# Window attention block with a routed feed-forward: block layouts of keys and values, dense probability tiles, the normalising step moved from the vector to the scalar engine, and another turn order

**Trace summary.** The page is one execution under the profiler, slowest core; times in us unless marked ns, Lnnn a source line. Parts: engine busy times, 40 slices in busy tenths (PEclk is TensorE's granted clock), DMA queues, the critical chain, the costliest instruction groups (busy, mean ns, idle before and its releaser), DMA issues.

```text
span 4800.6 us, 177112 instructions
## 1 busy us (share of the span) xinstructions
PE 4543.9 (95%) x66308; PEld 3402.3 (71%) x66308; DVE 3695.0 (77%) x9894; ACT 3135.6 (65%) x5758; POOL 2065.9 (43%) x2190
## 2 busy tenths in 40 slices
PE   5999999999999999999999999999999999999998
PEld 3777777777777777777777777777777776777776
DVE  6778777777777787777778777777777777777775
ACT  3666666666666666666666666666666666666665
POOL 2444444444444444444444444444444444444444
PEclk9999999999999999999999999999999999999999
DMA  2222222222222222222222222222222222222221
GB/s 63 67 65 58 57 67 62 58 58 68 61 58 58 68 61 58 68 63 58 62 68 58 56 64 63 60 58 59 66 62 58 57 65 65 56 58 63 66 57 36
DMA packets 337775, 292.02 MB, mean 61 GB/s; under 512 B 187115, under 2 KB 337643, under 8 KB 337740
## 3 DMA queue, kind: packets, MB, share of 16 engines
q1 hardware_dynamic: 334840, 289.92, 22.3%
q10 hardware_dynamic: 2900, 1.61, 0.1%
HBM read 40.92 MB, written 19.27 MB: 13 GB/s over the span
## 4 chain that ended last, share of the span: by engine, by line
PE 43%; SPq 30%; DVE 14%; issue 6%; DMA 6%; DVEq 0%; ACT 0%; POOL 0%; POOLq 0%; ACTq 0%
SPq L292 16%; PE mm L371 14%; SPq L287 12%; PE ps_s L427 10%; PE mm L488 8%; PE ps_o L451 7%; DVE xhat L759 4%; DMA x_in<-in_x 3%; DMA kd<-k 2%; PE ps_pt L436 2%; DVE that L759 2%; DVE prob L777 2%; SPq L282 1%; PE mm L382 1%; DVE st L750 1%
## 5 line engine op out<-in xcount | busy, mean ns | idle before, releaser
L488 PE MATMUL mm<-w2s,hT 128*64 128x96 f32 x24576 | 1138.3, 250 | 1.5 <-ACT hT L672 1.4
L488 PEld LDWEIGHTS mm<-w2s,hT 128*64 128x64 f32 x24576 | 1069.2, 139 | 89.8 <-issue 82.1
L672 ACT ACTIVATE hT<-mm,drop 128x392 f32<-128x392 f32 x1536 | 849.8, 587 | 421.8 <-PE mm L371 408.5
L1013 POOL TENSOR_TENSOR yb<-yb,b2s 128x384 f32<-128x384 f32 x512 | 580.1, 1133 | 1108.9 <-ACT yb L605 1108.7
L427 PE MATMUL ps_s<-kd,q 128*64 128x196 f32 x6144 | 644.7, 345 | 136.5 <-DMA kd<-k 121.5
L1021 POOL TENSOR_TENSOR yb<-yb,gate 128x384 f32<-128x384 f32 x512 | 518.9, 1014 | 587.4 <-DVE gate L890 557.3
L427 PEld LDWEIGHTS ps_s<-kd,q 128*64 128x64 f32 x6144 | 425.7, 139 | 281.0 <-issue 183.5
L605 ACT ACTIVATE yb<-mm 128x384 f32<-128x384 f32 x512 | 251.0, 490 | 543.9 <-PE mm L488 543.9
L371 PE MATMUL mm<-tT_high,w_high 97*128 97x392 f16 x1536 | 515.0, 335 | 7.1 <-DVE tT_low L856 1.8
L777 DVE SCALAR_TENSOR_TENSOR prob<-ps_s,score_scale,bias 128x392 f32<-128x392 f32 (+1 forms) x1024 | 485.7, 516 | 35.0 <-PE ps_s L427 34.9
L371 PE MATMUL mm<-tT_low,w_high 97*128 97x392 f16 x1536 | 505.8, 329 | 0.0
(11 more groups left out here) (123 smaller groups left out, 8271.8 us busy)
## 6 DMA issues: line engine op xcount, KB each, us to landing
vd<-v SPq DMA_DIRECT2D x512, 294.0 KB
kd<-k SPq DMA_DIRECT2D x512, 147.0 KB, 2.9
x_in<-in_x SPq DMA_DIRECT2D x384, 42.0 KB
xr<-in_x SPq DMA_DIRECT2D x384, 42.0 KB
out<-acc SPq DMA_DIRECT2D x384, 42.0 KB
x_in<-in_x SPq DMA_DIRECT2D x128, 21.0 KB
xr<-in_x SPq DMA_DIRECT2D x128, 21.0 KB
out<-acc SPq DMA_DIRECT2D x128, 21.0 KB
```

The source lines that it names most:

```text
L488: ins = nc.tensor.matmul(ps[lanes, t * C:(t + 1) * C], hT[:, e * EC + j, tokens], w2s[:, e * EC + j, :], start=(j == 0), stop=(j == EC - 1))
L672: nc.scalar.activation(hT[:, n, 0:T], mm[bank(f"up{n}")][:, 0:T], ACT.Gelu, scale=drop[:, 1:2]).then_inc(gelu_done, 1)
L1013: nc.gpsimd.tensor_tensor(yb[e][:, :, :], yb[e][:, :, :], b2s[:, e:e + 1, :].broadcast_to([LANES, TILES, C]), ALU.add).then_inc(biased_don ...
```

**Starting point.**

| | before |
|---|---|
| median of 3 runs | 4766.46 us (4762.11 to 4794.74) |
| the profiled execution | 4802.37 us, span 4800.6 us |
| PE busy | 4543.9 us (95%) |
| PE weight loads | 3402.3 us (71%) |
| DVE busy | 3695.0 us (77%) |
| ACT busy | 3135.6 us (65%) |
| POOL busy | 2065.9 us (43%) |
| DMA packets | 337775, of these 187115 under 512 B |
| SP queue held for POOL's sums, ahead of the store (L292) | 1370.5 us |
| chain that ended last, largest | PE 43%, SPq 30%, DVE 14%, issue 6%, DMA 6% |

**Reference program.**

```python
# _ln_c, _ln_t: (v - mean) / sqrt(var + eps) over the 96 channels
# attention of shifted 7 x 7 windows, N = 49 tokens, 12 heads of 32
x = jnp.roll(x, shift=(-3, -3), axis=(1, 2))
q, k, v = jnp.split(x @ w_qkv.T, 3, axis=-1)        # each cut into windows
dots = einsum('bhwid,bhwjd->bhwij', q, k) * scale + pos_emb[...] + mask
out = einsum('bhwij,bhwjd->bhwid', softmax(dots), v)
out = jnp.roll(out @ w_out.T + b_out, shift=(3, 3), axis=(1, 2))
# feed-forward: 4 experts, 96 -> 384 -> 96, the best 2 kept and weighed
probs = softmax(x @ gate_w + gate_b)
masked = probs * top2_mask; masked /= sum(masked) + 1e-9
h = gelu(x @ w1[e] + b1[e], exact)
y = h @ w2[e] + b2[e]
out = sum_e masked[e] * y[e]
# whole
x = x + attention(_ln_c(x))
x = x + ffn(_ln_t(x))
```

**Patch.**

- The kd tile is ordered [head][chunk][token] and vd [window parity][pair][head][...], so that every DMA piece is one run per partition on both sides (4,704 bytes for keys, 6,144 for values) where keys had three pieces of 1,568 and values four of 1,536. Values take partitions 0 to 97 in place of 0 to 48 and 64 to 112.
- The probability tiles have 49 columns per head, not 64; the transposes then have 98 rows of output, and the copies of them and the attention products use 98 partitions.
- Both normalising steps leave DVE. ACT computes Identity(scale * x + shift) with shift = -mean * rstd, which POOL makes with two more small operations. Waits are added on DVE so that statistics and x1 are not overwritten early.
- The turn orders of all engines and the ring are rewritten. In the SP queue the order was values(d+2), residual(d+2), x(d+4), keys(d+3), store(d); it becomes keys(d+3), residual(d+3), x(d+4), store(d), values(d+3).

```diff
-CLEARED_DVE, CLEARED_POOL = 11, 7
+CLEARED_DVE, CLEARED_POOL = 7, 7
...
-RING = (("up8", 0), ("q0", 3), ("k1", 3), ("down1", 0), ("k2", 3), ("out", 1), ("up9", 0), ("down2", 0), ("q1", 3),
-        ("q2", 3), ("v0", 3), ("up10", 0), ("up11", 0), ("v1", 3), ("v2", 3), ("T2", 1), ("v3", 3), ("down3", 0),
-        ("up0", 1), ("up1", 1), ("up2", 1), ("T1", 4), ("gate", 1), ("down0", 1), ("up3", 1), ("up4", 1), ("up5",
-        1), ("up6", 1), ("k0", 4), ("up7", 1))
+RING = (("up7", 0), ("up8", 0), ("q0", 3), ("k2", 3), ("out", 1), ("v0", 3), ("q1", 3), ("q2", 3), ("up9", 0),
+        ("down1", 0), ("up10", 0), ("v1", 3), ("up11", 0), ("down2", 0), ("T2", 1), ("down3", 0), ("up0", 1),
+        ("up1", 1), ("up2", 1), ("v2", 3), ("up3", 1), ("up4", 1), ("up5", 1), ("v3", 3), ("T1", 4), ("gate", 1),
+        ("down0", 1), ("k0", 4), ("k1", 4), ("up6", 1))
...
+        zero = sb("zero", [LANES, TILES])
...
+        shift1, shift2 = sb("shift1", [LANES, TILES]), sb("shift2", [LANES, TILES])
         xhat = sb("xhat", [LANES, TILES, C])
         xT = [sb(f"xT_{n}", [C, TW], F16) for n in ("high", "low")]
         q = sb("q", [128, CHUNKS, TW])
         k = sb("k", [128, CHUNKS, T])
-        kd = sb("kd", [128, CHUNKS, HC, T])
-        v = sb("v", [128, PAIRS, 2, HP, 2 * D])
-        vd = sb("vd", [128, NW, HP, 2 * D])
-        prob = [sb(f"prob{n}", [128, HEADS, SLOT]) for n in range(PAIRS)]
-        probT = [sb(f"probT{n}", [128, HP, 2, N]) for n in range(2)]
+        kd = sb("kd", [128, HC, CHUNKS, T])
+        v = sb("v", [128, 2, PAIRS, HP, 2 * D])
+        vd = sb("vd", [2 * N, 2, PAIRS, HP, 2 * D])
+        prob = [sb(f"prob{n}", [128, HEADS, N]) for n in range(PAIRS)]
+        probT = [sb(f"probT{n}", [2 * N, HP, 2, N]) for n in range(2)]
...
             def spread_keys():
                 for h in range(HC):
                     r = slice(h * D, h * D + D)
-                    sp.dma_start(kd[r, :, h, :], k[r, :, :]).then_inc(kd_done, 16)
+                    sp.dma_start(kd[r, h, :, :], k[r, :, :]).then_inc(kd_done, 16)
 
             def spread_values():
                 for odd in range(2):
                     for w2 in range(2):
-                        sp.dma_start(vd[SLOT * odd:SLOT * odd + N, w2:NW:2, :, :],
-                                     v[SLOT * w2:SLOT * w2 + N, :, odd, :, :]).then_inc(vd_done, 16)
+                        sp.dma_start(vd[N * odd:N * odd + N, w2, :, :, :].rearrange("p n h e -> p (n h e)"),
+                                     v[SLOT * w2:SLOT * w2 + N, odd, :, :, :].rearrange(
+                                         "p n h e -> p (n h e)")).then_inc(vd_done, 16)
...
             def turn(d):
-                if valid(d + 2):
-                    value_blocks(d + 2)
-                    load_residual(d + 2)
+                if valid(d + 3):
+                    key_blocks(d + 3)
+                    load_residual(d + 3)
                 if valid(d + 4):
                     load_x(d + 4)
-                if valid(d + 3):
-                    key_blocks(d + 3)
                 if valid(d):
                     store(d)
+                if valid(d + 3):
+                    value_blocks(d + 3)
...
-                        ins = nc.tensor.matmul(o, q[:, c, w * N:w * N + SLOT], kd[:, c, :, w * N:w * N + N],
+                        ins = nc.tensor.matmul(o, q[:, c, w * N:w * N + SLOT], kd[:, :, c, w * N:w * N + N],
...
-                    ins = nc.tensor.transpose(ps_pt[h // 4][:, (h % 4) * 128:(h % 4 + 1) * 128],
+                    ins = nc.tensor.transpose(ps_pt[h // 4][0:2 * N, (h % 4) * 128:(h % 4 + 1) * 128],
...
-                        ins = nc.tensor.matmul(o[r, h // 2, w2, :, :], vd[:, 2 * p + w2, h, :],
+                        ins = nc.tensor.matmul(o[r, h // 2, w2, :, :], vd[:, w2, p, h, :],
...
-                block = v[:, n, :, :, :].rearrange("p o h e -> p (o h e)")
+                block = v[:, :, n, :, :]
                 dst = bass.AP(tensor=block.tensor, offset=block.offset,
-                              ap=[block.ap[0], [2 * HP * D + D, 2], [2 * D, HP], [1, D]])
+                              ap=[block.ap[0], [PAIRS * 2 * HP * D + D, 2], [2 * D, HP], [1, D]])
...
-                    src = ps_pt[n][:, 0:heads * 128].rearrange("p (g s) -> p g s", s=SLOT)[:, :, 0:N]
+                    src = ps_pt[n][0:2 * N, 0:heads * 128].rearrange("p (g s) -> p g s", s=SLOT)[:, :, 0:N]
...
+            def normalise(dst, src, rs, shift, ready, done, s):
+                act.wait_ge(ready, s + 1)
+                for t in range(TILES):
+                    ins = nc.scalar.activation(dst[:, t, :], src[:, t, :], ACT.Identity, bias=shift[:, t:t + 1],
+                                               scale=rs[:, t:t + 1])
+                ins.then_inc(done, 1)
+
+            def second_normalise(s):
+                if not first(s):
+                    act.wait_ge(T2_filled, s)
+                normalise(that, x1, rs2, shift2, shifted2, that_done, s)
+
+            def first_normalise(s):
+                if not first(s):
+                    act.wait_ge(T1_filled, s)
+                normalise(xhat, x_in, rs1, shift1, shifted1, xhat_done, s)
...
-            def normalise(dst, src, mv, rs, rstd, done, s):
-                dve.wait_ge(rstd, s + 1)
-                for t in range(TILES):
-                    ins = nc.vector.tensor_scalar(dst[:, t, :], src[:, t, :], mv[:, t, 0:1], rs[:, t:t + 1],
-                                                  ALU.subtract, ALU.mult)
-                ins.then_inc(done, 1)
...
             def residual(i):
                 if not first(i):
                     dve.wait_ge(acc_done, (i - 1) * E + 1)
+                if not first(i):
+                    dve.wait_ge(that_done, i)
                 dve.wait_ge(xb_done, i + 1)
                 dve.wait_ge(out_filled, i + 1)
                 nc.vector.tensor_tensor(x1[:, :, :], mm[bank("out")][0:LANES, 0:TILES * C].rearrange(
                     "p (t c) -> p t c", c=C), xb[:, :, :], ALU.add).then_inc(x1_done, 1)
 
             def second_stats(s):
+                if not first(s):
+                    dve.wait_ge(that_done, s)
                 dve.wait_ge(x1_done, s + 1)
                 norm_stats(x1, st2, mv2, stats2, mean2, s)
 
             def first_stats(s):
+                if not first(s):
+                    dve.wait_ge(xhat_done, s)
                 dve.wait_ge(x_loaded, (s + 1) * 4 * 16)
                 norm_stats(x_in, st1, mv1, stats1, mean1, s)
...
-            def second_normalise(s):
-                if not first(s):
-                    dve.wait_ge(T2_filled, s)
-                normalise(that, x1, mv2, rs2, rstd2, that_done, s)
-
-            def first_normalise(s):
-                if not first(s):
-                    dve.wait_ge(T1_filled, s)
-                normalise(xhat, x_in, mv1, rs1, rstd1, xhat_done, s)
...
-            def root(mv, ve, rs, eps_col, aggregated, shifted, rstd, s):
+            def root(mv, ve, rs, shift, eps_col, aggregated, shifted, rstd, scaled, ready, s):
                 pool.wait_ge(aggregated, (s + 1) * TILES)
                 nc.gpsimd.tensor_tensor(ve[:, :], mv[:, :, 1], eps[:, eps_col, :], ALU.add).then_inc(shifted, 1)
                 pool.wait_ge(shifted, s + 1)
                 nc.gpsimd.tensor_tensor(rs[:, :], ve[:, :], minus_half[:, :], ALU.pow).then_inc(rstd, 1)
+                pool.wait_ge(rstd, s + 1)
+                nc.gpsimd.tensor_tensor(shift[:, :], mv[:, :, 0], rs[:, :], ALU.mult).then_inc(scaled, 1)
+                pool.wait_ge(scaled, s + 1)
+                nc.gpsimd.tensor_tensor(shift[:, :], zero[:, :], shift[:, :], ALU.subtract).then_inc(ready, 1)
...
```

More of the change, by code:

```diff
@@ L192, in metaformer_block @@
         rstd1 = sem("rstd1")
+        scaled1 = sem("scaled1")
+        shifted1 = sem("shifted1")
         xhat_done = sem("xhat_done")
@@ L228, in metaformer_block @@
         rstd2 = sem("rstd2")
+        scaled2 = sem("scaled2")
+        shifted2 = sem("shifted2")
         that_done = sem("that_done")
@@ L509, in turn @@
                 if valid(d):
+                    ffn_up(d, 7)
                     ffn_up(d, 8)
-                if valid(d + 1):
-                    attend(d + 1, 3)
                 if valid(d + 2):
                     turn_probs(d + 2, 0)
+                    scores(d + 2, 3)
                 if valid(d + 3):
                     queries(d + 3, 0)
[L517 to L520, removed]
                     keys(d + 3, 2)
@@ L523, in turn @@
                     out_project(d + 1)
+                if valid(d + 3):
+                    values(d + 3, 0)
+                    queries(d + 3, 1)
+                if valid(d + 2):
+                    turn_probs(d + 2, 1)
+                    attend(d + 2, 0)
+                if valid(d + 3):
+                    queries(d + 3, 2)
                 if valid(d):
                     ffn_up(d, 9)
-                    ffn_down(d, 2)
[L527 to L542, removed]
```

(143 more changed lines are left out.)

**Effect.** Change in run time: +11.6%.

The changed kernel takes 5322.76 us (median of 4 runs, 5321.1 to 5329.78) against 4780.6 us of the kernel before in the same session: 1.1156 times the time, 95% interval 1.1112 to 1.12. It is 11.6% slower. The forecast was 4690 us in a range of 4600 to 4800.

The account below looks back on a forecast made before the run. PE was taken to bound the kernel, with a floor near 35 us a turn. Terms of 1.0 us off, 0.2 off and 0.6 on gave 0.6 us net over 128 turns, about 77 us: 4690 us, range 4600 to 4800.

Parts of the forecast that it names:

- the wait for keys: PE's idle time ahead of the scores, 136.5 us in all, about 1 us a turn, expected to go almost whole.
- other waits: Term of the sum for PE's waits other than the one for keys: 0.2 us a turn off.
- banks freed late: ACT, working in order with more to do, frees PSUM banks later for PE: 0.6 us a turn on.
- PE is the bound, about 35 us of work a turn: PE is busy 34.98 us of a 36.70 us turn; products and columns stay, so the floor stays near 35 us.
- The best case stated, 220 us off: The most the change can win: about 1.7 us of PE idle time in each of 128 turns.
- Longer runs shorten the issue of the spreads: In the SP queue, issuing for 12.1 us of each turn, one run per partition shortens the issue; no separate size given.
- ACT's added work: 1,024 more instructions, under 3.3 us a turn, and two more table loads, 2.6 us; ACT is not the bound.
- The two extra table loads a turn: ACT's exponentials stand in three groups between gelus, before two: two more loads of 1283 ns, 2.6 us a turn.
- the 411 ns given as the most: Upper limit for each of ACT's 1,024 added instructions, taken from the mean of the probability copies.
- the 3.3 us given: Upper limit a turn for ACT's 1,024 added instructions at 411 ns at most.
- the 30.5 us given as the most: Upper limit of ACT's busy time in a turn, up from 24.6 us.
- The way to slower that the prediction named: Table loads and eight normalising instructions ahead of copies PE's banks need: 0.6 us a turn net loss; slower by over 1%: 0.17.

**Why the prediction was wrong.**

**The main cause.** The change made the kernel slower by 542 us because its turn orders bring the last attention products of one strip and the first of the next too close together, with one vd buffer between them. The value spread (the four DMA transfers that refill vd from v) may start only when the last pair of a strip is done, and the first pair of the next strip needs its landing. In the changed kernel that takes 11.6 us, from 2419.4 us (attention done) to 2431.0 us (landed), of which 8.57 us follow the start of the last of the four issues. PE's order holds only 8.4 us of other work in this stretch (2419.4 to 2427.8), so it waits 3.2 us in this turn and 450.6 us in the whole run. In the kernel before, the landing took as long (last landing at 2441.6 us, 11.9 us after the attention was done at 2429.65), but PE had 12.8 us of work up to the next attention products (2442.44), 0.9 us more than was needed, and the wait for vd was 7.0 us in the whole run. With the last attention products put ahead of three product groups and nothing taken away, PE's wait for vd fell to 6.4 us and the kernel to 4893.4 us. Cutting the value spread to a quarter of its bytes, which leaves out three of four blocks, took the wait away and gave 4543.8 us. With two copies of v and vd and all bytes moving, a turn took 34.80 us with PE busy throughout; that kernel as a whole took 4905.6 us, for its doubled loop body brought a stall of its own.

**The second half of the loss is clock.** After the 3.2 us of idle time the granted clock fell from 1.00 to 0.50 and stayed there until past 2436 us. The three groups behind the wait took 1.52, 2.07 and 3.18 us, and 0.91, 1.10 and 2.13 us where spare products kept the clock full: 2.6 us a turn. With 27 spare products in the idle time, and nothing else changed, the kernel took 5017.25 us, 305 us less. The Trainium skill, in TensorE: Matmul & The Clock Gate, "Part 1: The HAM clock gate", names two levels, 1.2 GHz for a cold array and 2.4 GHz for a busy one. The trace agrees: the granted clock goes between 0.50 and 1.00, and the same products take up to 1.9 times as long at the lower level (2.07 against 1.10 us). The sum of a turn: 34.8 us of work, 3.2 us idle, 2.6 us of clock make 40.6 us; the last attention products recurred after 40.8 us. Before, it was 34.98 us of work and 1.7 us idle.

**The step that failed: the wait for values.** The forecast was a sum of three terms a turn: 1.0 us off for the wait for keys, 0.2 us off for other waits and 0.6 us on for banks freed late. It held no term for the wait for values, which the kernel before had almost hidden; in effect it put that wait at nothing in the new order, without a reason. It measured 3.2 us idle and 2.6 us of clock behind it in each turn. The prediction said that values no longer stand ahead of the load of x, and did not ask what then stands behind the values' release. Both sides of that loop, 11.9 us of landing against 12.8 us of work, were in the trace of the kernel before.

**PE is the bound, about 35 us of work a turn: right as a floor.** A turn of 34.80 us without any wait is what the run with a quarter of the value bytes shows, and the undisturbed turns with two copies of v and vd. The best case stated, 220 us off, also appeared, at 4543.8 us, but only in the run that leaves out three of four value blocks; the fastest kernel that moves all bytes, the one before with only the new layouts, took 4741.3 us.

**The wait for keys would go: right.** PE's idle time ahead of the scores stood at 136.5 us and is 6.6 us now. It was not only hidden by the wait for values: with a quarter of the value bytes PE did not wait for values, and waited 4.7 us for keys in the whole run.

**Longer runs shorten the issue of the spreads: wrong.** The four issues of the value spread took 4.82 us in the kernel before, 4.88 us in the changed one and 4.96 us with only the new layouts put into the kernel before, though the pieces grew from 1,536 to 6,144 bytes. Those of the key spread took 2.62 us before and 4.68 us in the changed order, where they stand close behind the values. With only the new layouts the kernel took 0.9885 times the time before (0.98 to 0.9971). The Trainium skill, in DMA: Bandwidth & Descriptors, "Why small descriptors are slow (HBM only)", says that transfers inside SBUF do not pay the penalty for small descriptors. The trace agrees for the values: their issue did not change, and their last landing came 11.8 us after the first issue in both kernels.

**ACT's added work costs 0.6 us a turn in late banks: wrong here.** The two extra table loads a turn came as forecast (759 loads of 1283 ns, before 507 in the groups of gelu and exponentials). The normalising instructions took 465 and 455 ns each, above the 411 ns given as the most, but kept ACT busy for only 196.5 + 195.7 us, 3.1 us a turn against the 3.3 us given. ACT went from 24.6 to 29.5 us of a turn, under the 30.5 us given as the most. But with the wait for vd gone PE had no idle time with that load. ACT held PE back only when the last attention products were moved ahead of three product groups: then a table load, an exponential and a copy on ACT held them for 1.3 us a turn, and the kernel took 4893.4 us. The way to slower that the prediction named, ACT ahead of the three banks, with 4840 us, is not the one that came.

**What to carry to other kernels.**

When a turn order is rewritten, list each single buffer that a DMA refills, and for each compare two times from the trace: release to landing, and the work that the new order leaves between the last reader and the first. Where PE is the bound, look also at the granted clock behind each new gap: here 3.2 us of idle time cost 5.8 us a turn, and a gap of 1.3 us cost 2.7 us (1.3 + 0.7 + 0.7). Not every gap costs clock: in the turn of 36.70 us of the kernel before PE was idle for 1.7 us in all, and the granted clock was 1.00. An order judged by engine work alone can look as good as this one, with its 34.8 us of work a turn, and lose more than it wins to one landing.

**What was not expected of the hardware.**

- Even 1.3 us of idle time on PE (with the last attention products moved earlier) was followed by a stretch at the slow rate: 24 attention products took 1.53 us there and 0.84 us elsewhere in the same turn.
- A loop body of two turns in place of one brought a stall of about 3.4 us (206.2 us in 60 times) once in each pass, with the instruction queue at 11.35 MB where one turn per pass had 0.41 MB. The Trainium skill, in Runtime: NRT & Kernel Launch, "Instruction fetch mechanics", says that a taken branch to a target outside the window held on the engine forces a fetch and a stall. The trace agrees in that the stall comes once per pass of the longer body; no run tested the fetch apart from the stall, and how large the window is was not measured here.
- The normalising step on the vector engine had a mean of 785 ns for x_in and 329 ns for x1 with the same shape, and on ACT 465 and 455 ns.
